# Filling the score operands by direct copies, moving unit 1's projections in an order list, and masks in fp32r: an attention and feed-forward block on one core

## The chip, the cores and the metric

The kernel runs on one core of one Trainium2 chip. The metric is the device time of one launch in microseconds. Five engines take part: TensorE (PE, matmuls; its weight loads are listed as PEld), VectorE (DVE), ScalarE (ACT), GpSimd (POOL) and SyncE (SP, which here only issues DMAs). Each works through its own instruction stream in order and meets the others at semaphores.

## What is computed

The input is x, 2 batches of 1024 tokens of 128 channels. Cut to what matters:

```
h = layernorm(x) * (1 + ca) + sa
q, k, v = split(h @ c_attn_w.T + b)            # 16 heads of 8 channels
q_lat, k_lat, v_lat = q @ q2l.T + b, k @ kv2l.T + b, v @ kv2l.T + b   # 32 latents per head
q_lat, k_lat = rope(q_lat), rope(k_lat)
att = softmax(mask((q_lat @ wqk.T + b) @ k_lat.T / sqrt(32)))         # causal, 1024 x 1024
x = x + ga * (((att @ v_lat) @ l2o.T + b) @ cproj.T + b)
h = layernorm(x) * (1 + cb) + sb
top half of the tokens by (h @ w_router): h += sigmoid(score) * (gelu(h @ W1 + b1) @ W2 + b2)
out = x + gb * h
```

## The kernel before

**Units.** The 2 batches x 16 heads are worked off as 8 units (`NU`) of 4 heads (`G`) of one batch. A unit's 1024 query positions are two halves of 512, half 1 (the later positions) first: `HALVES = [1, 0]`. The causal scores of a unit are 12 chunks (`CHUNKS`, `NC`), 8 for half 1 and 4 for half 0; a chunk is 128 keys by up to 512 queries by 4 heads. Per chunk PE writes transposed scores (L1286), ACT takes the exponential (L507), POOL zeroes the upper triangle in diagonal chunks (L762), and PE multiplies with the values (L1300), two chunks late.

**Maxima.** Softmax needs each row's maximum before the exponential. PE therefore computes the scores a second time in the other orientation, in 38 tiles a unit (`MAXES`, `max_scores`, L1261). In a tile on the diagonal a further matmul adds a mask: `identb` is its weights and `maskb` (minus 1e30 above the diagonal) its moving operand (L1265), both bf16. There are 22 such mask matmuls a unit, 176 in all. DVE reduces every tile (L899). After the 27 tiles of half 1 the negated maxima are split in two parts, transposed on PE (`turn`, L1274), copied by ACT and sent by a small DMA issued from ACT (`turned`, L529) into rows 96 and 97 of the query operand, so that the score matmul subtracts them itself. A unit's scores wait for this row (`row_in`).

**Operands.** Scores need fp32 accuracy from fp32r matmuls. Query and key latents are therefore split in a high and a low part, held in `parts` [128, 4, 1024]: queries high and low, keys high and low. The partition of `parts` is latent x 4 + head. The matmul wants `stack[unit % 2]` [128, 2, 2, 4, 512] (queries or keys, half, head, position), in which 96 partitions are three groups of 32 latents: high, high, low for the queries and high, low, high for the keys. Before the change two steps do this for each of the four quarters (queries or keys, half). `stage` (L380, L382) copies a quarter to device memory with two DMAs, 512 and 256 KB, and `load_keys`, `load_first_queries` (SP) or `load_queries` (ACT) read the 768 KB back in one DMA, a partition's 8 KB at a time, once the unit two before has finished its scores of that half.

**Making the parts of a unit.** s8, [96, 2, 1024], is read from device memory by three DMAs of 256 KB (`load_s8`, L363), each into 32 partitions. PE then projects it in 8 matmuls (`project`, L1241, PROJ 0 to 7), ACT evicts (L484), POOL applies rope (L682, L685) and makes the low part of the keys (L690), PE applies wqk (`map_q`, L1247), ACT and DVE make the two query parts (L492, L891), ACT the high part of the keys (`k_high`, L499). For units 2 to 7 this is done during the chunks of the unit two before (`PREP`). Unit 0 has its own code at the start. Unit 1's s8 exists only after `q8` has been stored to device memory (`store_q8`, 1 MB a block, four blocks; `q8` occupies the memory of `stack[1]`).

**The order around the change.** `PRE` is a list that PE, ACT and DVE all walk before the first chunk. It holds the first 31 maximum tiles of unit 0, and behind certain tile numbers, given in `BEHIND`, the projections, the wqk maps and other pieces of unit 1. `turn` stands behind tile 26 and the last 4 tiles follow it. PSUM banks go round in this order, eight banks in `PRE`, so PE can run up to eight entries ahead of the readers. `MAX_AT` gives the chunks over which a unit's maxima are spread. SP's stream is written out by hand: for each unit queries staged, the next s8, keys staged, keys loaded.

Of the kernel before, what the change touches and what calls it, by code (L numbers as in the profile page):

```python
# [18 lines left out]
F32 = mybir.dt.float32  # L19
F32R = mybir.dt.float32r  # L20
# [9 lines left out]
G = 4  # L30
# [79 lines left out]
MAX_AT = {0: (0, 2), 1: (2, NC - 1), **{v: (NC * (v - 1) + 1, NC * v - 1) for v in range(2, NU)}}  # L110
# [6 lines left out]
def plan():  # L117
# [20 lines left out]
    for g in range(NC * NU):  # L138
# [3 lines left out]
        for left, rest in ((4, [("scores", 0, t)]), (3, [JOBS.get((g, 0))] + [("scores", 1, t)]),  # L142
# [30 lines left out]
def adaln_block(nc, d, out):  # L173
    with ExitStack() as ctx:
# [19 lines left out]
        identb = sb("identb", [128, 128], BF16)  # L194
        maskb = sb("maskb", [128, 128], BF16)
# [120 lines left out]
        q_staged, k_staged = ([sem(f"{name}{h}") for h in range(2)] for name in ("q_staged", "k_staged"))  # L316
# [18 lines left out]

        staged = nc.dram_tensor("operands", [2, 2, 2, SR, G * 512], F32, kind="Internal").ap()
# [13 lines left out]
        def _(sp):  # L350
# [20 lines left out]
            def stage(u, a, half):  # L371
# [4 lines left out]
                if u >= 2:  # L376
                    sp.wait_ge((queries_in, keys_in)[a][half], 16 * (u - 1))
                landed = (q_staged, k_staged)[a][half]
                rows = staged[u % 2, a, half].rearrange("(s l) (j n) -> s (l j) n", s=3, j=G)
                sp.dma_start(rows[a:a + 2].rearrange("s p n -> p s n"),  # L380
                             parts[:, 2 * a:2 * a + 2, n].bitcast(F32)).then_inc(landed, 16)
                sp.dma_start(rows[2 - 2 * a], parts[:, 2 * a, n].bitcast(F32)).then_inc(landed, 16)  # L382

            def load_keys(u, half):
                sp.wait_ge(k_staged[half], 32 * (u + 1))
                if u >= 2:
                    sp.wait_ge(score_mm, 2 * (NC * (u - 2) + LAST[HALVES.index(half)] + 1))
                sp.dma_start(stack[u % 2][0:SR, 1, half].bitcast(F32).rearrange("p j n -> p (j n)"),
                             staged[u % 2, 1, half]).then_inc(keys_in[half], 16)

            def load_first_queries(u, half):
                sp.wait_ge(q_staged[half], 32 * (u + 1))
                sp.dma_start(stack[u % 2][0:SR, 0, half].bitcast(F32).rearrange("p j n -> p (j n)"),
                             staged[u % 2, 0, half]).then_inc(queries_in[half], 16)

            stage(0, 0, 1)
            stage(0, 1, 1)
            load_first_queries(0, 1)
            load_keys(0, 1)
            for i in BLOCKS[:2]:  # L400
                store_q8(i)
            stage(0, 1, 0)
            sp.wait_ge(q8_out[0], 32)
            load_s8(1)
            load_keys(0, 0)
            stage(0, 0, 0)
            load_first_queries(0, 0)
# [5 lines left out]
            for u in range(1, NU):  # L413
                for half in HALVES:
                    stage(u, 0, half)
                if u + 1 < NU:
                    load_s8(u + 1)
                if u == 1:
                    for half in HALVES:
                        load_first_queries(u, half)  # L420
                for half in HALVES:
                    stage(u, 1, half)
                for half in HALVES:
                    load_keys(u, half)
# [8 lines left out]
        def _(act):  # L433
# [75 lines left out]

            def load_queries(u, ph):  # L510
                half = HALVES[ph]
                act.wait_ge(q_staged[half], 32 * (u + 1))
                act.wait_ge(score_mm, 2 * (NC * (u - 2) + LAST[ph] + 1))
                act.dma_start(stack[u % 2][0:SR, 0, half].bitcast(F32).rearrange("p j n -> p (j n)"),
                              staged[u % 2, 0, half]).then_inc(queries_in[half], 16)
# [23 lines left out]
            def gelu(k, f):  # L539
                if k == 0 and f == 0:  # L540
                    for h in range(2):
                        act.wait_ge(k_staged[h], 32 * NU)
                        act.wait_ge(q_staged[h], 32 * NU)
# [84 lines left out]
            for kind, n, u in PRE:  # L628
                if kind == "turn":
                    turned(u, n)  # L630
# [8 lines left out]
            k_high(1, 0)  # L639
            for t in range(NU):  # L640
                for c in range(NC):
                    g = NC * t + c
                    for kind, n, u in STEPS[g]:
                        if kind == "scores":
# [6 lines left out]
                            if n == 1 and c in LAST and t + 2 < NU:  # L651
                                load_queries(t + 2, LAST.index(c))
# [471 lines left out]
        def _(pe):  # L1124
# [125 lines left out]
            def max_scores(v, m):  # L1250
# [6 lines left out]
                pe.wait_ge(keys_in[part], 16 * (v + 1))  # L1257
                pe.wait_ge(queries_in[HALVES[ph]], 16 * (v + 1))
# [279 lines left out]
```

## Time and profile before

| | us |
|---|---|
| median of 2 timed runs (463.7 and 465.12) | 464.41 |
| the profiled execution's own time | 459.05 |
| its span, first to last instruction | 457.3 |
| PE busy | 401.7 |
| DVE busy | 303.1 |
| ACT busy | 262.2 |
| POOL busy | 189.4 |
| mean granted TensorE clock | 0.947 |

Times inside the trace are counted from the start of the span. Matmuls are pipelined, so that a busy PE need not be at its peak. "SPq" and "ACTq" are the issue of a DMA on these engines; a DMA in the chain of waits is shown from issue to landing.

### The profile page before, as it was taken

What the parts mean: (1) busy time and instruction counts of PE and PEld (TensorE: products, weight loads), DVE (VectorE), ACT (ScalarE), POOL (GpSimd) and SP (SyncE); (2) the same over time, 40 slices, a digit from 0 to 9 for tenths busy, and PEclk for the clock granted to TensorE, in tenths of its full rate; (3) what the DMA queues carried; (4) which work ended last, traced back from release to release, by engine and by line L of the source; (5) the groups of instructions that cost most, each with busy time, mean ns of one, the idle gap of its engine ahead of it and who ended that gap; (6) DMA issues with size and microseconds to landing.
All of it is one profiled execution on the core that took longest, in us unless ns stands there. A gap on an engine that the chain in (4) does not pass through costs nothing.

```text
span 457.3 us, 7182 instructions
## 1 busy us (share of the span) xinstructions
PE 401.7 (88%) x2394; PEld 232.2 (51%) x2394; DVE 303.1 (66%) x667; ACT 262.2 (57%) x394; POOL 189.4 (41%) x195
## 2 busy tenths in 40 slices
PE   3797782799999999999999999999978998999786
PEld 2354342454655555465555546555555543475556
DVE  6789594267857766875776688577647970732683
ACT  3276340447666767766666776666625757836270
POOL 3300575333846468387654638465400234012000
PEclk9889795579999999999999999999979999999999
DMA  8178799912891594379159438912950000001001
GB/s 275 54 242 315 200 330 274 295 71 74 249 234 71 144 292 121 139 222 262 72 148 297 124 129 232 252 71 87 275 125 1 0 3 4 1 1 47 0 1 47
DMA packets 26803, 66.07 MB, mean 144 GB/s; under 512 B 2256, under 2 KB 7152, under 8 KB 23568
## 3 DMA queue, kind: packets, MB, share of 16 engines
q1 hardware_dynamic: 24144, 54.41, 38.8%
q10 hardware_dynamic: 2624, 11.21, 9.4%
q8 instruction: 20, 0.33, 0.3%
q14 instruction: 15, 0.12, 0.1%
HBM read 34.94 MB, written 30.41 MB: 143 GB/s over the span
## 4 chain that ended last, share of the span: by engine, by line
PE 65%; DMA 10%; DVE 9%; ACT 6%; issue 5%; POOL 2%; ACTq 1%; SPq 0%; DVEq 0%
PE ps L1261 16%; PE ps L1300 14%; PE ps L1286 13%; DVE pm L899 5%; PE ps L1379 3%; PE ps L1247 3%; PE ps L1265 3%; PE ps L1316 3%; DMA stack<-nmT 2%; PE ps L1241 2%; DMA extra<-in_vmap 2%; ACT probs L507 2%; DMA q_scratch<-stack 2%; DMA stack<-operands 2%; ACT rope L484 1%
## 5 line engine op out<-in xcount | busy, mean ns | idle before, releaser
L899 DVE TENSOR_REDUCE pm<-ps 128x1 f32<-128x512 f32 (+3 forms) x304 | 190.0, 657 | 85.8 <-PE ps L1265 67.0
L507 ACT ACTIVATE probs<-ps 128x1024 f32<-128x1024 f32 (+1 forms) x192 | 151.2, 811 | 100.2 <-PE ps L1286 99.4
L1261 PE MATMUL ps<-stack 96*128 96x512 f32 (+3 forms) x384 | 137.9, 406 | 19.3 <-DMA stack<-nmT 8.8
L1286 PE MATMUL ps<-stack 98*128 98x512 f32 (+3 forms) x384 | 115.7, 391 | 1.2 <-ACT probs L507 1.0
L1261 PEld LDWEIGHTS ps<-stack 96*128 96x128 f32 x384 | 71.2, 202 | 85.6 <-issue 77.4
L682 POOL TENSOR_TENSOR rope<-rope,tables 128x512 f32<-128x512 f32 x56 | 70.9, 1276 | 80.1 <-ACT rope L484 80.0
L762 POOL TENSOR_SCALAR_AFFINE_SELECT probs<-probs 128x512 f32<-128x512 f32 x64 | 40.9, 639 | 136.8 <-ACT probs L507 136.8
L1300 PE MATMUL ps<-probs,vu 128*32 128x512 f32 (+3 forms) x768 | 82.0, 499 | 2.5 <-ACT oc L537 2.4
L1286 PEld LDWEIGHTS ps<-stack 98*128 98x128 f32 x384 | 67.7, 198 | 15.9 <-issue 6.8
L484 ACT ACTIVATE rope<-ps,consts 128x512 f32<-128x512 f32 x56 | 38.0, 685 | 20.4 <-PE ps L1241 15.6
L1265 PE MATMUL ps<-maskb,identb 128*128 128x128 bf16 (+2 forms) x176 | 48.0, 273 | 0.0
L685 POOL TENSOR_TENSOR rope<-rope 128x512 f32<-128x512 f32 x28 | 35.8, 1277 | 2.2
L1241 PE MATMUL ps<-s,wsplit 96*128 96x512 f32 x64 | 28.9, 471 | 4.3 <-DMA s<-q_scratch 3.2
L1265 PEld LDWEIGHTS ps<-maskb,identb 128*128 128x128 bf16 x176 | 18.2, 104 | 26.5 <-issue 21.3
L1300 PEld LDWEIGHTS ps<-probs,vu 128*32 128x32 f32 x768 | 15.4, 108 | 20.4 <-issue 12.2
L690 POOL TENSOR_TENSOR parts<-rope,parts 128x512 fp32r<-128x512 f32 x14 | 17.9, 1279 | 3.6 <-ACT parts L499 3.6
L1247 PE MATMUL ps<-rope,weights 128*128 128x512 f32 x30 | 17.8, 677 | 1.7 <-DVE rope L1050 1.4
L891 DVE SCALAR_TENSOR_TENSOR parts<-ps,bqk,parts 128x512 fp32r<-128x512 f32 x16 | 12.0, 749 | 10.3 <-ACT parts L492 10.2
L492 ACT ACTIVATE parts<-ps,bqk 128x512 fp32r<-128x512 f32 x16 | 11.0, 688 | 13.0 <-PE ps L1247 12.6
L1241 PEld LDWEIGHTS ps<-s,wsplit 96*128 96x128 f32 x64 | 12.8, 206 | 8.5 <-DMA s<-q_scratch 3.3
L1316 PE MATMUL ps<-late,weights 128*128 128x512 f32 x32 | 15.2, 608 | 1.7 <-ACT late L575 0.9
L1379 PEld LDWEIGHTS ps<-w2g,parts 128*128 128x128 f32 x128 | 14.6, 192 | 1.6 <-issue 0.8
(161 smaller groups left out, 357.4 us busy)
## 6 DMA issues: line engine op xcount, KB each, us to landing
operands<-parts SPq DMA_DIRECT2D x32, 512.0 KB, 3.0
stack<-operands SPq DMA_DIRECT2D x20, 768.0 KB, 7.2
stack<-operands ACTq DMA_DIRECT2D x12, 768.0 KB, 7.0
operands<-parts SPq DMA_DIRECT2D x32, 256.0 KB, 3.4
s<-q_scratch SPq DMA_DIRECT2D x21, 256.0 KB, 4.7
q_scratch<-stack SPq DMA_DIRECT2D x4, 1024.0 KB, 9.2
xs<-in_x SPq DMA_DIRECT2D x4, 256.0 KB, 6.8
tables<-in_tables SPq DMA_DIRECT2D x1, 1024.0 KB, 7.0
```

The source lines that it names most:

```text
L484: nc.scalar.activation(rope_tile(u, a, half, rot), ps[:, BANK["proj", n, u], :], ACT.Identity, bias=bias).then_inc(proj_ev, 1)
L507: nc.scalar.activation(probs[:, c % RING, 2 * pair:2 * pair + 2, 0:w], E[pair][:, :, 0:w], ACT.Exp).then_inc(exp_done, 1)
L682: nc.gpsimd.tensor_tensor(r, r, table[:, 512 * half:512 * half + 512], ALU.mult).then_inc(rope_step, 1)
L685: nc.gpsimd.tensor_tensor(plain, plain, rotated, ALU.add).then_inc(rope_done, 1)
L762: nc.gpsimd.affine_select(out=p, in_=p, compare_op=ALU.is_ge, fill=0.0, base=0, pattern=[[0, G], [1, 128]], channel_multiplier=-1).then_in ...
L899: nc.vector.tensor_reduce(pm[v % 2][:, i // 4, i % 4, j:j + heads, part], ps[:, BANK["max", m, v], 0:heads * w].rearrange("p (j n) -> p j ...
L1241: mm(bank_free("proj", n, u), wsplit[:, 2 * a + rot, :], s8[:, a, 512 * half:512 * half + 512], start=True, stop=True).then_inc(proj_mm, 1)
L1247: mm(bank_free("wqk", ph, u), wqk, rope_tile(u, 0, half, 0), start=True, stop=True).then_inc(wqk_mm, 1)
L1261: ins = mm(bank[:, j, :], st[0:SR, 0, i // 4, j0 + j, 128 * (i % 4):128 * (i % 4) + 128], st[0:SR, 1, part, j0 + j, 0:w], start=(j == 0), ...
L1265: ins = mm(bank[:, :, w - 128:w], identb[:], maskb[:].rearrange("p (o n) -> p o n", o=1).to_broadcast([128, heads, 128]), start=False, sto ...
L1286: ins = mm(E[pair][:, n, 0:w], st[0:SR + 2, 1, k // 4, j, 128 * (k % 4):128 * (k % 4) + 128], st[0:SR + 2, 0, q, j, off:512], start=True, ...
L1300: ins = mm(O[32 * j:32 * j + 32, off:512], vu[t % 2][:, k, j, :], probs[:, c % RING, j, 0:w], start=(k == 0), stop=(c in LAST), skip_group ...
```

## The change

The two steps over device memory become one: three DMAs of 256 KB copy a quarter from `parts` straight into the three groups of 32 partitions of `stack`. ACT issues none of them any more. `parts` may be overwritten only when these copies have landed, and the copies may start only when the unit two before has released the stack. SP's order for units 2 to 7 is: the next s8, then queries half 1, keys half 1, keys half 0, queries half 0. In `PRE` unit 1's pieces move, `k_high(1, 0)` now stands ahead of `turned` on ACT, unit 1's maxima begin one chunk later, and identity and mask are stored as fp32r.

```diff
-MAX_AT = {0: (0, 2), 1: (2, NC - 1), ...}
+MAX_AT = {0: (0, 2), 1: (3, NC - 1), ...}
-BEHIND = {3: [("proj", 0, 1), ("proj", 1, 1)], 4: [("proj", 2, 1), ("proj", 3, 1)], 6: [("rows", 1, 0)], 8: [("rows", 2, 0)],
-          10: [("wo", 0, 0)], 13: [("wqk", 0, 1)], 14: [("proj", 4, 1)], 15: [("proj", 5, 1)],
-          19: [("wqk", 1, 1)], 20: [("proj", 6, 1)], 21: [("proj", 7, 1)], NM_END[0] - 1: [("turn", 0, 0)]}
+BEHIND = {2: [("rows", 1, 0)], 4: [("rows", 2, 0)], 6: [("proj", 0, 1), ("proj", 1, 1)], 7: [("proj", 2, 1), ("proj", 3, 1)],
+          9: [("wo", 0, 0)], 15: [("wqk", 0, 1)], 16: [("proj", 4, 1)], 17: [("proj", 5, 1)],
+          21: [("wqk", 1, 1)], 22: [("proj", 6, 1), ("proj", 7, 1)], NM_END[0] - 1: [("turn", 0, 0)]}
-        identb = sb("identb", [128, 128], BF16)
-        maskb = sb("maskb", [128, 128], BF16)
+        identb = sb("identb", [128, 128], F32R)
+        maskb = sb("maskb", [128, 128], F32R)
@@ SP: stage, load_keys, load_first_queries go; this comes
+            def stack_up(u, a, half):
+                n = slice(512 * half, 512 * half + 512)
+                for done in ((qH_done, qL_done), (kH_done, kL_done))[a]:
+                    sp.wait_ge(done, 2 * u + HALVES.index(half) + 1)
+                if u == 1:
+                    for out_done in q8_out:
+                        sp.wait_ge(out_done, 32)
                 if u >= 2:
                     sp.wait_ge(score_mm, 2 * (NC * (u - 2) + LAST[HALVES.index(half)] + 1))
+                for s in range(3):
+                    part = 2 * a + (s == 1 + a)
+                    sp.dma_start(stack[u % 2][32 * s:32 * s + 32, a, half].bitcast(F32).rearrange("p j n -> p (j n)"),
+                                 parts[:, part, n].bitcast(F32)).then_inc((queries_in, keys_in)[a][half], 16)
@@ SP's stream
+            stack_up(0, 0, 1); stack_up(0, 1, 1); store_q8(1); store_q8(0); stack_up(0, 1, 0)
+            load_s8(1); stack_up(0, 0, 0); store_q8(2); store_q8(3); w2g; wait for q8_out[1]
             for u in range(1, NU):
-                for half in HALVES:
-                    stage(u, 0, half)
-                if u + 1 < NU:
+                if u > 1 and u + 1 < NU:
                     load_s8(u + 1)
+                for a, half in ((0, 1), (0, 0), (1, 1), (1, 0)) if u == 1 else ((0, 1), (1, 1), (1, 0), (0, 0)):
+                    stack_up(u, a, half)
+                    if u == 1 and (a, half) == (0, 0):
+                        load_s8(2)
@@ ACT: q_high, k_high (and gelu's first wait), load_queries gone
-                    act.wait_ge(q_staged[half], 32 * u)
+                    act.wait_ge(queries_in[half], 48 * u)
-                    act.wait_ge(k_staged[half], 32 * u)
+                    act.wait_ge(keys_in[half], 48 * u)
                 if kind == "turn":
+                    k_high(1, 0)
                     turned(u, n)
@@ PE: max_scores
-                pe.wait_ge(keys_in[part], 16 * (v + 1))
-                pe.wait_ge(queries_in[HALVES[ph]], 16 * (v + 1))
+                pe.wait_ge(keys_in[part], 48 * (v + 1))
+                pe.wait_ge(queries_in[HALVES[ph]], 48 * (v + 1))
```

(The four lines of SP's stream up to the loop are written short; each call stands on its own line in the code.)

## Rows read from the trace of the kernel before

**Rows 1.** The page, PE's busy tenths in 40 slices of the span (11.4 us each).

```profile
PE   3797782799999999999999999999978998999786
```

**Rows 2.** Busy time by stretch: bounds, length, engines, granted clock, DMA share, GB/s.

```profile
50.00:57.00 7.00, 7.00 (x19) 3.58 (x17) 3.03 (x5) 3.12 (x5) 5.84 (x5) 0.51 0.67 185
...
83.20:98.00 14.80, 14.65 (x42) 9.71 (x42) 7.20 (x13) 7.69 (x9) 7.64 (x6) 0.51 0.56 155
...
126.70:166.50 39.80, 38.45 (x236) 21.23 (x236) 28.63 (x52) 27.15 (x41) 22.71 (x22) 1.00 0.58 168
```

**Rows 3.** Chain that ended last, 33 to 84 us: start, duration, what.

```profile
33.94 8.94 DMA q_scratch<-stack
...
44.23 5.38 DMA s<-q_scratch
...
71.74 10.88 DMA stack<-nmT
...
83.22 0.66 PE ps L1261
```

**Rows 4.** DVE in order of time, 46 to 71 us; brackets: idle before, releaser.

```profile
46.18 2.34 DVE L899 TENSOR_REDUCE pm<-ps 128x4 f32<-128x512 f32 x4
51.10 0.56 DVE L899 TENSOR_REDUCE pm<-ps 128x1 f32<-128x384 f32 x1 [2.58 <-PE ps L1265]
...
57.77 1.29 DVE L899 TENSOR_REDUCE pm<-ps 128x1 f32<-128x512 f32 x2 [0.97 <-PE ps L1265]
...
66.07 4.26 DVE L899 TENSOR_REDUCE pm<-ps 128x1 f32<-128x512 f32 x7
...
70.80 0.17 DVE L914 TENSOR_TENSOR nms<-nm,nms 128x16 fp32r<-128x16 f32 x1
```

**Rows 5.** POOL in order of time, unit 1's four ropes: first, third, end of fourth.

```profile
51.08 2.50 POOL L682 TENSOR_TENSOR rope<-rope,tables 128x512 f32<-128x512 f32 x2 [34.65 <-ACT rope L484]
...
61.31 2.50 POOL L682 TENSOR_TENSOR rope<-rope,tables 128x512 f32<-128x512 f32 x2 [2.60 <-ACT rope L484]
...
67.72 1.26 POOL L685 TENSOR_TENSOR rope<-rope 128x512 f32<-128x512 f32 x1
```

**Rows 6.** Busy time by stretch, for the DMA rate (last number) at full queues.

```profile
37.00:43.00 6.00, 3.67 (x11) 1.30 (x11) 5.83 (x13) 3.26 (x6) 0.00 (x0) 1.00 1.03 399
45.00:49.00 4.00, 1.46 (x12) 1.11 (x10) 3.52 (x7) 1.19 (x2) 0.00 (x0) 1.00 0.98 208
...
76.00:80.00 4.00, 0.00 (x0) 0.00 (x0) 0.00 (x0) 0.00 (x0) 2.63 (x1) 0.50 1.02 255
```

**Rows 7.** The page, DMA issues: KB each, median us from issue to landing.

```profile
operands<-parts SPq DMA_DIRECT2D x32, 512.0 KB, 3.0
stack<-operands SPq DMA_DIRECT2D x20, 768.0 KB, 7.2
```

**Rows 8.** PE in order of time, 157 to 163 us: maximum tiles and masks.

```profile
157.83 0.61 PE L1261 MATMUL ps<-stack 96*128 96x128 f32 x4
...
162.34 0.44 PE L1261 MATMUL ps<-stack 96*128 96x384 f32 x1
162.63 0.23 PE L1265 MATMUL ps<-maskb,identb 128*128 128x128 bf16 x1
162.66 0.59 PE L1286 MATMUL ps<-stack 98*128 98x384 f32 x2
```

**Rows 9.** The page, weight loads of tiles and of masks: busy, mean ns.

```profile
L1261 PEld LDWEIGHTS ps<-stack 96*128 96x128 f32 x384 | 71.2, 202 | 85.6 <-issue 77.4
...
L1265 PEld LDWEIGHTS ps<-maskb,identb 128*128 128x128 bf16 x176 | 18.2, 104 | 26.5 <-issue 21.3
```

**Rows 10.** Waits over the whole span: us in total, times, longest.

```profile
PEld ps L1261 <- DMA stack<-operands: 3.7, 4, 2.0
```

**Rows 11.** PE in order of time: last scores of unit 0.

```profile
128.13 0.64 PE L1286 MATMUL ps<-stack 98*128 98x128 f32 x4
```

**Rows 12.** Chain that ended last: the second wqk map during unit 1.

```profile
148.72 1.01 PE ps L1247 x2
```

More of the change, by code:

```diff
@@ L109 @@
 NM_PRE = NM_END[0] + 4
-MAX_AT = {0: (0, 2), 1: (2, NC - 1), **{v: (NC * (v - 1) + 1, NC * v - 1) for v in range(2, NU)}}
+MAX_AT = {0: (0, 2), 1: (3, NC - 1), **{v: (NC * (v - 1) + 1, NC * v - 1) for v in range(2, NU)}}
 STEP_COST, COPY_COST, HIGH_COST, JOB_COST, LATE_COST, MAX_COST = 400, 600, 600, 650, 800, 90
@@ L315, in adaln_block @@
         keys_in, queries_in = ([sem(f"{name}{h}") for h in range(2)] for name in ("keys_in", "queries_in"))
-        q_staged, k_staged = ([sem(f"{name}{h}") for h in range(2)] for name in ("q_staged", "k_staged"))
         row_in, vu_done = [sem(f"row_in{h}") for h in range(2)], sem("vu_done")
@@ L369, in store_q8 @@
                 sp.dma_start(scratch[:, :, n], q8[:, :, n].bitcast(F32)).then_inc(q8_out[i // 2], 16)
-            def stage(u, a, half):
+            def stack_up(u, a, half):
                 n = slice(512 * half, 512 * half + 512)
@@ L375, in stage @@
                     sp.wait_ge(done, 2 * u + HALVES.index(half) + 1)
[L376 to L385, printed above, removed]
+                if u == 1:
+                    for out_done in q8_out:
+                        sp.wait_ge(out_done, 32)
                 if u >= 2:
                     sp.wait_ge(score_mm, 2 * (NC * (u - 2) + LAST[HALVES.index(half)] + 1))
[L388 to L399, printed above, removed]
+                for s in range(3):
+                    part = 2 * a + (s == 1 + a)
+                    sp.dma_start(stack[u % 2][32 * s:32 * s + 32, a, half].bitcast(F32).rearrange("p j n -> p (j n)"),
+                                 parts[:, part, n].bitcast(F32)).then_inc((queries_in, keys_in)[a][half], 16)
+            stack_up(0, 0, 1)
+            stack_up(0, 1, 1)
             for i in BLOCKS[:2]:
                 store_q8(i)
-            stage(0, 1, 0)
+            stack_up(0, 1, 0)
             sp.wait_ge(q8_out[0], 32)
             load_s8(1)
-            load_keys(0, 0)
-            stage(0, 0, 0)
-            load_first_queries(0, 0)
+            stack_up(0, 0, 0)
             for i in BLOCKS[2:]:
@@ L413, in _ @@
             for u in range(1, NU):
-                for half in HALVES:
-                    stage(u, 0, half)
-                if u + 1 < NU:
+                if u > 1 and u + 1 < NU:
                     load_s8(u + 1)
[L418 to L424, printed above, removed]
+                for a, half in ((0, 1), (0, 0), (1, 1), (1, 0)) if u == 1 else ((0, 1), (1, 1), (1, 0), (0, 0)):
+                    stack_up(u, a, half)
+                    if u == 1 and (a, half) == (0, 0):
+                        load_s8(2)
             od = out.rearrange("b (t p) c -> p (b t) c", p=128)
@@ L508, in exps @@
                                      ACT.Exp).then_inc(exp_done, 1)
[L510 to L515, printed above, removed]
             def turned(v, ph):
@@ L541, in gelu @@
                     for h in range(2):
-                        act.wait_ge(k_staged[h], 32 * NU)
-                        act.wait_ge(q_staged[h], 32 * NU)
+                        act.wait_ge(keys_in[h], 48 * NU)
+                        act.wait_ge(queries_in[h], 48 * NU)
                 act.wait_ge(f1_mm, FT * k + f + 1)
@@ L638, in _ @@
                     rows_out(n)
-            k_high(1, 0)
             for t in range(NU):
@@ L650, in _ @@
                             exps(t, c, n)
-                            if n == 1 and c in LAST and t + 2 < NU:
-                                load_queries(t + 2, LAST.index(c))
                             if n == 0 and c == COPY_STEP[0] and t < NU - 1:
```

1 line of the change is left out of this document (removed).

## The prediction

> **What bounds the kernel now.** I read the slices of the page first, then the busy times by stretch, the chain that ended last, and at its two weak places the engines in order of time.
>
> PE is busy for nine tenths and more of nearly every slice from about 91 us on [rows 1]. A whole unit takes 39.80 us of which PE is busy 38.45, at the full clock of 2.4 GHz, while DVE (28.63), ACT and POOL have room and the DMA engines are busy 0.58 of the time [rows 2]. So from there on only what TensorE itself is spared comes back in the end. What the change does to the transfers pays there only where PE waited for them: 3.7 us in four waits, by the weight loads [rows 10].
>
> Ahead of it lies a start in which PE is not the bound. The chain goes through the store of q8 (issued 33.94, landed 42.88), the read of unit 1's s8 (landed 49.61), and the row of negated maxima (issued 71.74, landed 82.62), after which the first scores run at 83.22 [rows 3]. Between them stand DVE's 27 reductions. DVE starts them at 46.18 but is idle four times before 58 us, of which the first (2.58) and the last (0.97) stand in the rows and all four add up to 6.2 [rows 4]: PE sat behind unit 1's projections, which wait for s8, and then ran the stretch from 50 to 57 us at 0.51 of the clock, the 1.2 GHz level [rows 2]. From 57.77 DVE is never idle, and 512-column tiles follow each other every 4.26 / 7 = 0.61 us. Everything by which the first scores come sooner should stay to the end, since what follows is PE's own work.
>
> **The order in `PRE`: 5.2 us.** Seven tiles now stand ahead of the first projection. They are over 4 us of DVE work (2.34 for the first four [rows 4]), and PE may run eight entries ahead, so s8 may land as late as now and DVE still has tiles. Without the idle 6.2 us the split maxima, ready at 70.97 now [rows 4], would be ready at 64.8, and the row could be issued 0.77 later, as now, at 65.5.
>
> What is late next is POOL, because `k_high(1, 0)` stands ahead of the row on ACT and needs unit 1's fourth rope. POOL begins at 51.08, 1.5 after s8 has landed, and two ropes back to back take 67.72 + 1.26 - 61.31 = 7.67, so four take 15.3; today it also waits 2.6 between the second and the third [rows 5], which the earlier wqk maps should cover. s8 comes sooner: q8's second store takes 8.94 from issue to landing [rows 3], but its two blocks of 1.05 MB are 5.3 at 399 GB/s [rows 6]; the rest is the read-back ahead of it, which goes. I take 2.5 sooner, s8 at about 47. Then PE's own work sets the first projection (seven tiles and two row products, begun about 1.5 ahead of DVE's first reduction, some 4.5 in all), at about 49, and POOL begins at 50.3, ends at 65.6; `k_high` (about 0.6) and the copy bring the row's issue to 66.5. That is 5.2 less than 71.74. Bounds: 6.2 if POOL is no hindrance, 4 if s8 lands as now and POOL starts at 51.1 with a stall of half a microsecond.
>
> **The row's landing: 6.4 us.** It takes 10.88 now [rows 3]. Ahead of it SP's stream has the staging of two query quarters (1.57 MB), s8 (0.79 MB) and two read-backs (1.57 MB), which begin once DVE has made the last query part, just before its last seven tiles at 66.07 [rows 4]. At the rates of the three kinds, 399, 208 and 255 GB/s [rows 6], these are 3.9 + 3.8 + 6.2 = 13.9 us of work, until 80: the row, landed at 82.62, came out near their end. After the change one quarter and s8 are ahead of it, 1.57 MB; that part is then made five tiles before DVE's end at about 64, so they begin at 61.5.
>
> No row shows a copy from SBUF to 32 partitions of SBUF. The nearest from below is the s8 read, 208 GB/s [rows 6], which also fills groups of 32 partitions but comes from device memory; from above the write out of SBUF, 399. I take 208, by the destination: 3.8 us for a quarter. With 399 it would be 2.0 and the row another 2 us sooner. The Trainium skill, page "SBUF — State Buffer", section on the DMA port swizzle, speaks against the change: 32 neighbouring partitions reach only 8 of the 16 ports, and partitions 32 to 63 the same 8. By its port rate (an estimate from that page) a quarter would be 3.6 us. The rate of rows 6 agrees with it.
>
> Two such loads (two times 3.8) end at 69.1, so the row lands near 71: 4.5 after its issue. Bounds: 3.0, what a small write takes [rows 7], and 10.88. Gain 10.88 - 4.5 = 6.4. The first scores then start 0.6 later, at 71.6 instead of 83.2.
>
> **The masks: 2 us.** A tile of 384 columns ends at 162.78, the mask at 162.86, and the two score matmuls of 384 columns behind it at 163.25 [rows 8]. From tile end to their end are 0.47; two times 384 columns at 2.4 GHz are 0.32, with the 0.015 a matmul that back-to-back ones lose 0.35. The bf16 mask thus costs 0.12 to 0.13, though its 128 columns are 0.05. Matmuls in fp32r of 128 columns come one every (0.61 - 0.28) / 3 = 0.11 [rows 8], with 0.28 for one alone, a little over the bf16 mask's 0.23 (with 0.23 it would be 0.13 and nothing gained). As fp32r the mask should cost 0.11 or, behind a long tile which hides its weight load, less: 0.015 to 0.025 saved, times 128 of the 176 masks (the 128-column ones), 1.9 to 3.2; the 48 wider ones change nothing. I take 2, as not every place is bound by PE; the bounds are 3.2 gained and the loss of the third rival.
>
> **The rest: 0.5 us.** PE's waits for stack loads, at most 3.7 in all [rows 10], mostly go, since a load takes 7.2 after a staging write of 3.0 [rows 7] and a direct copy has one landing instead of two. Most of these waits lay over other stalls. A quarter is three issues as before (two writes and a read), so SP's time is the same; ACT is spared 12 issues. The DMA engines have 3.15 MB a unit to write at 399, the same to read at 255 and s8, 7.9 + 12.3 + 3.8 = 24.0 us, which is 0.60 of a unit and fits the 0.58 seen [rows 2]; afterwards 15.1 + 3.8 = 18.9.
>
> New waits are hidden, I think. `parts` is now held until the copy has landed, and the copy of the queries of half 0, last in SP's order, waits for the unit's last scores, done at 128.8 [rows 11]. Two quarters at 3.8 and some 3 for issue and landing give 139.4; the next write to that part comes behind the wqk map that ends at 149.7 [rows 12]. That leaves 10 us. If it went, ACT would stand at `q_high` with the exponentials queued behind it, and PE behind these. That unit 1's maxima begin a chunk later moves the same work within a unit, and I cost it at nothing, as PE is the bound there.
>
> **Sum.** 5.2 + 6.4 + 2 + 0.5 = 14.1. The profiled execution took 459.05 and becomes 445; the median of the timed runs is 5.4 above it, and from 464.41 the forecast is 450.3. Its own range: the row between 3.0 and 7 us, the order between 4 and 6.2, the masks 0 to 3.2, gives 446 to 454.5. A difference under 2% (9.3 us) is what a measurement of this kernel can't well tell from none.
>
> **Rivals.**
>
> The row still lands late, or ACT issues it late. It keeps taking 10.88 after its issue, because the keys' copies are issued about then and join it. For it: it was overtaken by transfers issued near it before. Against it: their bytes are halved. Then 5.2 + 2.5 = 7.7 remain: 456.7, within 454 to 460. A POOL chain 4 us later ends in the same place.
>
> The clock comes back sooner. From 83.2 to 98 PE ran 14.8 us at 0.51 of the clock, busy 14.65, where ACT has 7.69 of work [rows 2]. At the full clock that stretch is bound by ACT and shrinks by up to 7. For it: PE's idle time ahead of the first scores is shorter, since the row lands sooner. Against it: even so PE ran slow for the whole stretch, and it still idles some microseconds before. With half of the 7 the time is 446.8; 443 with all of it.
>
> The masks' weight loads come on the path, and the kernel gets slower. They take 104 ns in bf16 and 202 in fp32r [rows 9]; if all 176 differences show, they cost 17.2, and 464.41 - 12.1 + 17.2 = 469.5. It decides against the change from 0.19 us a mask. Against it: fp32r matmuls with such loads come every 0.11 us [rows 8], so the loads overlap. The Trainium skill, page "TensorE: Matmul & The Clock Gate", section on the weight-path modes, has this rival as a rule: the fast weight load serves 128 columns of a type that is not FP32. The 104 against 202 agrees; what it costs the stream it does not say.
>
> The copies into 32 partitions are slow. At 100 GB/s a quarter takes 7.9: two quarters delay q8 to 47.8, s8 lands at 59.5, POOL's chain ends at 76, and the row, behind two more quarters and s8, lands near 93: 10 us later than now, 472. It turns against the change below about 130 GB/s. Against it stands 208 [rows 6].
>
> **Chances.** Forecast 0.54, row late 0.22, clock 0.13, mask loads 0.06, slow copies 0.05. The range 443 to 459 leaves out the last two and the edges of the others. Faster by over 2% (below 455.1): nearly all of the forecast and of the clock case, a little of the late row, 0.68. Slower by over 2% (above 473.7): part of the slow copies, 0.03. Within 2%: 0.29.
>
> **What would show it.** DVE idle by less than 1 us in all between 46 and 58; `k_high(1, 0)` on ACT at about 65.6 and the row's issue within 1 us behind it; the row landing 4 to 5 later and the first scores near 71.6; s8 landing before 49; a DMA share near 0.48 in a unit, and a quarter landing within 6 us; a unit of 39.4 to 39.6 us instead of 39.8, a mask and its successor 0.02 closer. It is wrong if ACT stands at `k_high` or `q_high` for microseconds, if units grow, or if the first scores stay behind 76.

## The result, and the profile after

The changed kernel took 504.25 us (median; 501.47 to 506.64) beside 463.5 for the kernel before on the same chip: ratio 1.0896, 95% interval 1.0852 to 1.094. That is slower by 9%, where 450.3 was forecast. Times given are medians of all timed executions, while ratios and their intervals compare only the undisturbed (fast) executions of each kernel, so a ratio is not the quotient of the two medians. The profiled execution took 504.41 with a span of 502.7, 45.4 more than before's 457.3.

Where the 45.4 us lie is read from the start of each unit's first score matmul. The first one comes 8.0 later, and the seven intervals from unit to unit grow from 46.1, five of 39.8 and 46.2 to 48.0, 44.6, 47.6, 47.3, 47.5, 47.6 and 46.1, together 37.3 more. What follows the last unit's first scores takes 82.2 in both.

The page of the changed kernel: PE's busy tenths and granted clock by slice, what HBM moved, and issues with KB each and median us to landing.

```profile
PE   3897652799889959996998799699968898999886
...
PEclk9799675589999978996999599969987999999999
...
HBM read 9.77 MB, written 5.24 MB: 30 GB/s over the span
...
stack<-parts SPq DMA_DIRECT2D x96, 256.0 KB, 9.5
```

PE's row now has a dip near the start of most units where [rows 1] had nines, and the clock's row dips with it. The read-back is gone, but a copy needs 9.5 us to land, three times a staging write [rows 7]. The waits over the whole span name who is late (total, times, longest):

```profile
PE ps L1255 <- DMA stack<-nmT: 23.2, 5, 4.9
PE ps L1230 <- DMA stack<-nmT: 12.5, 1, 12.5
```

What is late is the row of maxima, once at the start (12.5) and then ahead of the first scores of units 2 to 6, and not a copy. Around the start of unit 2, SP, ACT and PE in order of time:

```profile
168.70 13.48 SPq L380 DMA_DIRECT2D stack<-parts  x12
...
172.70 0.65 ACTq L500 DMA_DIRECT2D stack<-nmT  x1
...
184.38 1.22 PE L1255 MATMUL ps<-stack 98*128 98x512 f32 x2 [4.74 <-DMA stack<-nmT]
```

At 168.7 SP begins the twelve copies for unit 3. Six of them are issued by 172.4, when half 1 of the operands is free, and the other six from 178.4 on, when half 0 is. ACT sends the row that unit 2's first scores need at 172.70, behind the first six, and PE stands for 4.74 until it has landed, 11.6 after its issue (11.64 in the chain). Busy times by stretch, columns as in [rows 2]:

```profile
168.70:187.00 18.30, 13.19 (x89) 8.38 (x81) 8.99 (x18) 8.24 (x14) 10.29 (x11) 0.89 1.00 125
...
184.40:186.80 2.40, 2.40 (x6) 1.62 (x6) 0.00 (x0) 1.16 (x2) 0.00 (x0) 0.50 1.04 125
186.80:197.10 10.30, 10.08 (x51) 7.54 (x50) 4.75 (x8) 6.42 (x9) 6.54 (x6) 0.69 0.77 93
...
187.10:234.40 47.30, 41.64 (x236) 25.88 (x236) 28.53 (x51) 27.12 (x41) 26.31 (x24) 0.90 0.62 86
```

The DMA engines are full (share 1.00) and move 125 GB/s. The prediction took 208. Behind PE's stand the clock is at 0.50, the 1.2 GHz level, and averages 0.69 over the next 10 us. The last line is a stretch of one unit's length, with the 236 matmuls of the 39.80 in [rows 2]. It is 7.5 longer: PE's idle time is 4.3 more (5.66 against 1.35), and its work 41.64 - 38.45 = 3.2 more, at the lower clock.

The chain of waits through the start, beside [rows 3]:

```profile
33.91 10.33 DMA q_scratch<-stack
...
46.81 7.84 DMA s<-q_scratch
...
75.88 14.79 DMA stack<-nmT
...
91.22 0.66 PE ps L1230
```

s8 lands at 54.65 instead of 49.61, the row is issued at 75.88 instead of 71.74 and takes 14.79 instead of 10.88.

### The profile page after: what moved, and what is told of

It is laid out like the page before. It is cut to its first block, busy times and chain, and to the rows that moved or that the text cites. A ratio compares the mean times of both kernels' runs of the same rounds, so it can differ in the third digit from the quotient of the medians.

```text
span 502.7 us, 7162 instructions
## 1 busy us (share of the span) xinstructions
PE 417.1 (83%) x2394; PEld 260.1 (52%) x2394; DVE 304.2 (61%) x667; ACT 263.6 (52%) x394; POOL 189.9 (38%) x195
## 4 chain that ended last, share of the span: by engine, by line
PE 62%; DMA 20%; DVE 8%; issue 5%; ACT 4%; ACTq 1%; SPq 0%; DVEq 0%
PE ps L1230 15%; DMA stack<-nmT 14%; PE ps L1255 14%; PE ps L1269 12%; PE ps L1210 3%; DVE pm L868 3%; PE ps L1216 3%; PE ps L1348 3%; PE ps L1234 3%; PE ps L1285 3%; DMA q_scratch<-stack 2%; DMA extra<-in_vmap 2%; DMA s<-q_scratch 2%; ACT probs L485 1%; PE ps L1314 1%
## 5 line engine op out<-in xcount | busy, mean ns | idle before, releaser
L1230 PE MATMUL ps<-stack 96*128 96x512 f32 (+3 forms) x384 | 139.0, 410 | 18.4 <-DMA stack<-nmT 12.5
L1255 PE MATMUL ps<-stack 98*128 98x512 f32 (+3 forms) x384 | 119.8, 403 | 27.1 <-DMA stack<-nmT 23.2
L1230 PEld LDWEIGHTS ps<-stack 96*128 96x128 f32 x384 | 76.7, 214 | 82.2 <-issue 74.9
L1255 PEld LDWEIGHTS ps<-stack 98*128 98x128 f32 x384 | 71.4, 209 | 45.2 <-DMA stack<-nmT 24.4
L1269 PE MATMUL ps<-probs,vu 128*32 128x512 f32 (+3 forms) x768 | 84.5, 513 | 2.7 <-ACT oc L508 2.7
L1234 PE MATMUL ps<-maskb,identb 128*128 128x128 f32 (+2 forms) x176 | 49.4, 281 | 0.0
L1234 PEld LDWEIGHTS ps<-maskb,identb 128*128 128x128 f32 x176 | 38.1, 216 | 2.7 <-issue 0.5
L1210 PE MATMUL ps<-s,wsplit 96*128 96x512 f32 x64 | 31.4, 512 | 6.9 <-DMA s<-q_scratch 5.7
L1210 PEld LDWEIGHTS ps<-s,wsplit 96*128 96x128 f32 x64 | 14.3, 231 | 15.1 <-issue 6.0
L1216 PE MATMUL ps<-rope,weights 128*128 128x512 f32 x30 | 19.0, 720 | 1.5 <-DVE rope L1019 1.3
```

The source lines that it names most:

```text
L1210: mm(bank_free("proj", n, u), wsplit[:, 2 * a + rot, :], s8[:, a, 512 * half:512 * half + 512], start=True, stop=True).then_inc(proj_mm, 1)
L1216: mm(bank_free("wqk", ph, u), wqk, rope_tile(u, 0, half, 0), start=True, stop=True).then_inc(wqk_mm, 1)
L1230: ins = mm(bank[:, j, :], st[0:SR, 0, i // 4, j0 + j, 128 * (i % 4):128 * (i % 4) + 128], st[0:SR, 1, part, j0 + j, 0:w], start=(j == 0), ...
L1234: ins = mm(bank[:, :, w - 128:w], identb[:], maskb[:].rearrange("p (o n) -> p o n", o=1).to_broadcast([128, heads, 128]), start=False, sto ...
L1255: ins = mm(E[pair][:, n, 0:w], st[0:SR + 2, 1, k // 4, j, 128 * (k % 4):128 * (k % 4) + 128], st[0:SR + 2, 0, q, j, off:512], start=True, ...
L1269: ins = mm(O[32 * j:32 * j + 32, off:512], vu[t % 2][:, k, j, :], probs[:, c % RING, j, 0:w], start=(k == 0), stop=(c in LAST), skip_group ...
```

## The experiments

**Which part of the change costs.** Three kernels, each the kernel before with one part of the change.

```diff
 copies_only: stack_up, its SP order and the waits on queries_in/keys_in; PRE, MAX_AT and bf16 masks as before
 order_only:  BEHIND, MAX_AT and k_high(1, 0) ahead of turned; staging and bf16 masks as before
 masks_only:  identb, maskb BF16 -> F32R
```

> The kernel before with the direct copies alone: old order in the list, unit 1's maxima from chunk 2, masks in bf16. If the copies are the cause, most of the 45 us of the span stay: units of about 47 us instead of 39.8, the time near 505. If the new order or the fp32r masks share the blame, it is clearly below, 480 to 495.

Measured: 511.09, ratio 1.1143 (1.107 to 1.1216). First scores came 7.5 later than before, and the intervals were 50.7, five of 47.6 to 48.0, and 46.2. So the copies alone cost all of the loss, and somewhat more than it.

> The kernel before with the new order alone (BEHIND, MAX_AT and the place of k_high), staging over device memory kept. My prediction's first term: the row issued 4 to 5 us earlier, first scores 4 to 5 us earlier or more, the time 458 to 460 against 463.5. The rival: s8 lands too late as before and the row still lands behind the read-backs, then 462 to 464.

Measured: 453.31, ratio 0.9873 (0.9805 to 0.9941). The time came out below both cases, though its trace, which is of its slowest execution (457.05), has the row issued at 72.21 and the first scores at 84.4, no sooner than before.

> The kernel before with identity and mask in fp32r alone. The prediction's third term: 0 to 3 us faster, 2 as the middle, units of 39.4 to 39.6 us. The rival, weight loads of 0.2 us on the path: up to 17 us slower.

Measured: 462.47, ratio 0.997 (0.9901 to 1.0039). A full unit in its trace:

```profile
133.00:172.65 39.65, 38.29 (x238) 23.07 (x236) 28.62 (x51) 27.16 (x41) 24.08 (x23) 1.00 0.60 175
```

That is 39.65 against 39.80 [rows 2], 0.15 for 22 masks. In the timed runs masks_only can't be told from no change.

**What a copy costs by itself.** The kernel before, with copies added behind its last output. Each set, of three copies of 256 KB unless said otherwise, is waited for ahead of the next.

```diff
+for g in range(3):                                       # A
+    sp.dma_start(group(g, 0, 0), P[:, g, one])           # 128 partitions x 2 KB -> 32 x 8 KB
+landed(3)
+...                                                      # B to K
```

> The kernel before, with copies measured one kind after another behind its last output, each kind twice. All are of 256 KB in packets of 2 KB unless said otherwise, three at a time and then awaited. A: from 128 partitions to groups of 32 partitions of SBUF, as the change does. B: the same, three times into partitions 0 to 31. C: 128 partitions to 128 partitions within SBUF. D: 128 partitions to device memory. E: device memory to groups of 32 partitions, 8 KB each. F: 768 KB from device memory to 96 partitions. G: 32 to 32 partitions within SBUF, 8 KB each. H: two groups from SP and the third twice from ACT at once. I: six copies as in A, and about 2 us behind the first the row of maxima from ACT. J: the row beside six writes as in D. K: the row alone. A: 6.2 us of flow and 2 more to the landing (126 GB/s, as in the profile after). If 32 partitions as the target are the cause, B is like A or slower, C and D flow in 2.0 us (400 GB/s), and E is slow as well. If the cause is that both ends lie in SBUF, C is as slow as A and E and F are faster. If it is that four source partitions write to one at a time, G is fast and A slow. H at over 126 GB/s in all if the two sets of ports work side by side. I: if the row waits for all that was issued before it, it lands 12 us or more after its issue, in J within 5, in K within 2.

SP in order of time: each line is one set, and the next line begins when it has landed.

```profile
454.65 1.92 SPq L449 DMA_DIRECT2D late<-parts  x3
462.84 1.84 SPq L453 DMA_DIRECT2D late<-parts  x3
470.97 1.81 SPq L457 DMA_DIRECT2D probs<-parts  x3
474.72 1.32 SPq L461 DMA_DIRECT2D operands<-parts  x3
478.18 1.25 SPq L466 DMA_DIRECT2D late<-operands  x3
483.56 0.30 SPq L469 DMA_DIRECT2D late<-operands  x1
488.69 1.96 SPq L473 DMA_DIRECT2D probs<-late  x3
```

A (three groups of 32) takes 8.19 and B (one group thrice) 8.13, but C (128 partitions to 128 inside SBUF) 3.75, D (128 to device memory) 3.46, E (device memory to 32 partitions) 5.38 and G (32 to 32 inside SBUF, L473) 5.87. So what makes A slow is neither SBUF as source and target (C) nor 32 target partitions alone (E, G). Two copies from SP and at the same time two from ACT into partitions 64 to 95 moved 128 GB/s, where A moved 127: a second target region and a second issuing engine gained nothing.

The last sets (I, J, K) show how the row of maxima queues. Alone, its first packet ends 1.29 us after its issue and its last 1.72. Issued 1.93 behind the first of six copies, which SP issues about 0.64 apart, its first packet ends after 6.74 and its last after 7.8; beside six writes to device memory they are 2.17 and 2.97. During the wait behind the copies:

```profile
509.60:516.50 6.90, 0.00 (x0) 0.00 (x0) 0.00 (x0) 0.01 (x1) 0.00 (x0) 0.50 1.07 124
```

In these 6.9 us the engines moved 856 KB, 3.3 copies: the row came out about when the three to four copies issued ahead of it were done, though another engine had issued it. The Trainium skill, page "DMA: Bandwidth & Descriptors", section on queues, rings and completion order, says that a DMA engine takes turns between the queues it has work for, a packet from each, and that such a packet is typically 9 to 17 descriptors. If a descriptor is one of the 128 pieces of a copy, eight for each of 16 DMA engines, the row should by that rule have begun after one to two copies (an estimate from that page). It took 5.45 us longer than alone, which is 2.6 copies at 126 GB/s; the trace agrees only if the packets were longer than that.

> The kernel before, and behind its last output further copies, each set of three of 256 KB measured by itself, twice. First (A) the three copies of the changed kernel again: 128 partitions of 2 KB into 32 partitions of 8 KB, 8.2 us in the run before. Then five variants that each take one property away: (L) 32 partitions to 32 partitions inside SBUF, but cut into pieces of 2 KB; (M) device memory into 32 partitions in pieces of 2 KB; (N) 128 rows of 2 KB of device memory into 32 partitions, four rows to each; (O) 128 partitions into 64; (Q) 32 partitions of 8 KB into 128 partitions of 2 KB. Theory 1, the piece size: whatever has pieces of 2 KB and ends in 32 partitions takes about 8 us, so L, M and N all take 8, while with pieces of 8 KB the same targets took 5.4 and 5.9. Theory 2, four source partitions to one target partition inside SBUF: only A is slow; L about 5.9, M and N about 5.4. Theory 3, few target partitions: O lies halfway between 8.2 and 3.75 (about 6) and Q, which has 128 targets, takes about 4 to 6.

```profile
462.01 1.90 SPq L448 DMA_DIRECT2D late<-parts  x3
470.16 2.22 SPq L452 DMA_DIRECT2D probs<-parts  x3
476.39 1.84 SPq L456 DMA_DIRECT2D probs<-q_scratch  x3
482.55 1.83 SPq L460 DMA_DIRECT2D late<-q_scratch  x3
488.39 1.91 SPq L465 DMA_DIRECT2D probs<-parts  x3
496.57 2.50 SPq L470 DMA_DIRECT2D probs<-late  x3
502.72 1.91 SPq L448 DMA_DIRECT2D late<-parts  x3
```

A took 8.15, L (32 to 32 in pieces of 2 KB) 6.23, M (device memory to 32, pieces of 2 KB) 6.16, N (the same from 128 rows) 5.84, O (128 to 64) 8.18 and Q (32 to 128) 6.15. Theory 1 falls: the piece size costs at most 0.8 (M against E). Theory 3 falls too: with 64 targets it is no faster than with 32. Theory 2 as put had only A slow, and O, with two source partitions to a target, is as slow. What is left is a wider form of it, two or four source partitions poured into one target inside SBUF: only A, B and O have that, and only they are slow. Why they are is open.

**Why a slow copy costs each unit 7 us.** The copies of a unit are 12 x 262 KB / 126 GB/s = 25.0 us, with s8 28.8, still less than a unit of 39.8. So the loss is either the row that queues behind them, or their time itself, or SP's order of waits. In row_first SP holds back part of a unit's copies until the row for the unit about to start has landed. For units 2 to 7 that part is the last nine of the twelve, not the last six as was expected, because keys half 1 come second there; for unit 1 it is the last six. And in the changed kernel six copies stood ahead of the row, not twelve.

```diff
 def stack_up(u, a, half):
+    if u >= 1 and (a, half) == (1, 1):
+        sp.wait_ge(row_in[1], 16 * u)
```

> The changed kernel with one more wait: from unit 1 on SP issues the last six copies of a unit (k_low and the product parts) only when the row of that unit's maxima has landed, so that the row's transfer stands behind six copies at most instead of twelve. Theory 1, the loss of each unit is the row that queues behind copies: the row then lands within 3 to 5 us of its issue, the scores of units 2 to 7 start without the wait of 4.9 us, the clock stays up, and the interval from unit to unit falls from 47.5 to 40 to 42 us; with the start as it is, 465 to 475 us. Theory 2, the copies slow the unit by what they take in themselves (DMA engines, the ports of SBUF), wherever the row stands: the intervals stay at 47 and the time at about 500. A third case lies between them: the copies that are issued later land too late for the unit's first scores, and the wait comes back as one for the stack; then the interval is 43 to 47 and the wait named before the first score is for a copy.

Measured: 482.03, ratio 1.053 (1.0465 to 1.0595). By the spans, 479.2 against 502.7, about half of the 45.4 us comes back. The intervals are 45.2, 42.5, four of 44.0 to 44.5 and 47.1. That is nearest to the third case, with the wait for a copy not at the first scores but 6.6 us behind them, at the following unit's maximum tiles. Its waits, the chain at the start of unit 2, and the copies issued behind the row:

```profile
PE ps L1232 <- DMA stack<-parts: 21.9, 6, 4.2
...
PE ps L1232 <- DMA stack<-nmT: 5.6, 1, 5.6
```
```profile
165.99 4.47 DMA stack<-nmT
...
172.38 6.84 DMA stack<-parts
179.22 0.04 issue
179.26 0.66 PE ps L1232 x4
...
170.53 6.38 SPq L382 DMA_DIRECT2D stack<-parts  x9
```

The row lands in 4.47, and what is late next are the copies for the following unit's maxima. A wait that holds back fewer copies was not tried. At the start the row was most of the loss: its wait falls from 12.5 to 5.6, and the tile behind it from 91.22 to 84.47, still 1.25 later than before.

In the next two, issues and waits stay where they are and the volume shrinks. From unit 2 on they leave out all but one row of the second and third group, or of the third alone, so these parts of the operands keep old values.

```diff
 for s in range(3):
+    rows = 32 if u < 2 or s < 1 else 1        # third_volume;  s < 2: two_thirds_volume
-    sp.dma_start(stack[u % 2][32 * s:32 * s + 32, ...], parts[:, part, n])
+    sp.dma_start(stack[u % 2][32 * s:32 * s + rows, ...], parts[0:4 * rows, part, n])
```

> The changed kernel, but from unit 2 on the second and third group of each stack are cut to one row of 8 KB, so that of the twelve copies of a unit four are whole and eight nearly empty: a third of the volume, the same twelve issues with the same waits, in the same places of SP's order. The two correction products of the scores then use old low parts for units 2 to 7; that part of the computation is left wrong. Theory 1, the copies' own time is the loss (twelve at 126 GB/s are 25 us of an interval, and the row and the last copies stand behind them): four take 8.3 us, the row lands within 4 us of its issue, and the intervals from unit 2 to unit 7 fall from 47.5 to 39.7 to 40.5 us; with the start as in the changed kernel, about 470 us. Theory 2, the order of issues and waits on SP is the loss (the row's due time, the wait for the parts): intervals stay near 47, time near 500.

Measured: 463.72, ratio 1.0109 (1.0077 to 1.014).

> As the run with a third of the volume, but only the third group of each stack is cut to one row from unit 2 on: two thirds of the volume, 16.6 us of copies in each unit; the product with the low part of the keys uses old values, which is left wrong. If the loss grows steadily with the volume, the intervals are 42 to 44 us and the time about 485. If it is a threshold (copies hidden as long as the last lands ahead of the next unit's first scores), they are at 40 as with a third, and the whole loss comes from the last third; then about 470 us.

Measured: 466.94, ratio 1.0153 (0.9976 to 1.033). A unit of third_volume, then the clock's row on the page of two_thirds_volume and a unit of it:

```profile
136.00:175.60 39.60, 38.22 (x238) 23.02 (x237) 28.55 (x51) 27.14 (x40) 23.20 (x23) 1.00 0.23 50
```
```profile
PEclk9999776559999999999999999999999999997999
```
```profile
135.40:175.40 40.00, 38.62 (x242) 23.29 (x239) 29.02 (x55) 27.15 (x40) 23.01 (x23) 1.00 0.48 75
```

The five full intervals from unit 1 on are 39.65 to 39.67 with a third and 39.9 to 40.0 with two thirds, and in both the clock is up from about 104 us on through these units. SP's order of waits is therefore no cause, and the loss is a threshold: 16.7 us of copies a unit are hidden (unit 2's row has its last packet end 6.0 after its issue), 25 are not (10.0). The times in the trace of the changed kernel say where the threshold lies for the row. It is issued 4.0 us behind the first copy, and the scores are due 6.8 later in the kernel before (issued 162.94, unit 2's first scores 169.71), together 10.8. The six copies ahead of it take 12.5 at 126 GB/s, and the four full ones of two thirds 8.3. The start, which both leave as in the changed kernel, still costs them 7.0 and 7.3 us.

**What staging can do.** The change's other two parts, with the staging of before.

```diff
 order_masks: order_only and masks_only together
 order_masks_swap, on SP, u == 1:
+    stage(u, 1, half)             # ahead of load_first_queries(1), not behind
 early_store, further, in SP's first part:
+    store_q8(2); store_q8(3)      # ahead of load_first_queries(0, 0), which waits
+    w2g                           # behind unit 1's loads
```

> The kernel before with the new order at the start and the masks in fp32r, but the staging by way of device memory kept. Each alone gave 0.987 and 0.997. If the two are independent, the product, 0.984, so about 456 us where before takes 463.5, with first scores at 82 to 83 us; if the order's gain was only a different clock in the last interval, 0.99 to 1.0. It is the changed kernel without its copies: if the copies make the whole loss, this one is 48 us shorter than the changed kernel (504.3).

Measured: 455.57, ratio 0.9902 (0.9835 to 0.9969), as the product had it, and 48.7 below the changed kernel, which has only the copies more. The row was issued at 68.45 and the first scores came at 73.7, ten earlier than before (83.8), but unit 0 then took 49.7: PE waited 4.9 for stack loads.

> The same as the kernel with order and masks, and on SP the two loads of unit 1's first-pass queries stand behind the staging of its second tensor instead of ahead of it. In the run with the new order alone the row's transfer was issued at 72.2 us and landed only at 82, behind transfers that SP had issued before it. Theory 1, the row waits for the transfers that stand in the engines' queues ahead of it: with less ahead of it it lands by 77 to 79, the first scores begin 3 to 5 us earlier and the time is 451 to 453 us. Theory 2, the row's own transfer takes its 8 to 10 us whatever stands ahead: first scores as before and the same time within 1 us, or slightly later because the loads of queries land later.

Measured: 451.88, ratio 0.9891 (0.9826 to 0.9956). Neither theory holds as put: the row's last packet ended 3.5 and 3.6 after its issue in order_masks and in this kernel, because the profiled execution of order_masks had already issued it (68.45) ahead of s8 (68.67) and the read-backs. The times of the two kernels are not told apart.

> The kernel with the new order, the fp32r masks and the moved loads of queries, staging kept, with two further moves on SP: the store of the second half of the projected queries and keys (2 MB, ready at 45.6 us, issued there at 55.3 behind a wait) stands ahead of that wait, and the two loads of the feed-forward weights (0.5 MB) stand behind unit 1's loads. Theory: the transfer engines have nothing to do from 54 to 56 us and are then full until 93 us, and unit 1's first-pass tiles wait for the last load (landed 91.2); 5 to 6 us of transfers leave that stretch, the load lands 4 to 6 us earlier, unit 0's interval falls from 49 to 45 to 47 us and the time to 447 to 449. Rival: the load that unit 0 itself needs next now stands behind the 2 MB and lands as much later, so the same time or 1 to 3 us more.

Measured: 447.14, ratio 0.9703 (0.9583 to 0.9822), in the range of the theory. The DMA engines between 46 and 66 us, order_masks_swap first, then early_store:

```profile
46.00:56.00 10.00, 7.15 (x34) 5.05 (x33) 8.01 (x17) 3.89 (x8) 3.70 (x3) 1.00 0.68 179
56.00:66.00 10.00, 6.21 (x19) 3.42 (x19) 9.95 (x17) 4.31 (x7) 9.84 (x9) 0.93 0.99 327
```
```profile
46.00:56.00 10.00, 7.46 (x37) 5.36 (x35) 7.26 (x16) 4.20 (x8) 2.64 (x3) 1.00 0.98 320
56.00:66.00 10.00, 6.23 (x19) 3.42 (x19) 9.95 (x18) 4.30 (x7) 9.84 (x9) 1.00 0.80 272
```

The transfers move into the gap, the first scores stay at 75.3, and unit 0 takes 45.8 instead of 49.0.

> The same kernel as the run with the early store, in five rounds on whatever chip comes, since its interval there (0.958 to 0.982) straddled what counts as no change. If the gain is the 8 us from the first scores and the 4 us of unit 0's interval that its trace showed, the ratio is 0.970 to 0.976, some 448 us; if that job flattered it, as its kernel before spread from 456 to 474, it is 0.98 to 0.985 and not told from the kernel with order, masks and moved loads (0.989).

Measured: 450.96 beside 463.16, ratio 0.976 (0.9698 to 0.9822). It lies at the edge of the first band, with an interval that reaches into the second. So this kernel is faster than the kernel before, by 2 to 3% in both runs, though not surely by more than 2%; both times are far below the changed kernel's 504.25.

## Why the prediction was wrong

Direction and size were both wrong: 14 us of gain were forecast, and 45 of loss measured in the profiled executions. The range given, 446 to 454.5, was also narrower than its own bounds, which add up to 446.6 and 456.0; that decided nothing here. By its steps:

**The rate of a copy, the first step that failed.** "No row shows a copy from SBUF to 32 partitions of SBUF"; the prediction took 208 GB/s by the destination and 399 as the other bound. Set A runs at 127. I had called 208 the nearest row from below, and nothing made it a lower bound: it shares the destination with the copy but not the source, and A is slower than anything with either property alone. The port rule of the Trainium skill ("SBUF — State Buffer", section on the DMA port swizzle) agreed with 208 and was taken as confirmation. It fits the sets of 5.4 to 6.2 us, which have 32 partitions at one end or at both. It also fits that O gains nothing over A, since by that page 64 partitions reach the same 8 ports. But it does not give A, which takes a third to a half longer than those.

**New waits are hidden: the second failure, and the larger one.** 37.3 of the 45.4 us lie in the units, where every case of mine, the slow-copy rival included, had no price. That rival put the turning point at about 130 GB/s and 10 us at the start for 100 GB/s. The start cost 8.0 at 127, but there was nothing in it for the units. My check was that the DMA engines' work of a unit fits in a unit (24.0 before, 18.9 after), and at 126 GB/s it would still have fitted, 28.8 of 39.8. What counts is how much of it may begin only when the unit two before releases the stack, and what is due behind it. Before, only the read-back (12.3 us, an estimate from [rows 6]) stood there, since staging writes need no stack. After, all twelve copies do, 25 us almost without a gap, six on the release of each half. The row for the unit about to start is due inside the first six, and the first maximum tiles of the unit after it are due behind them. The volume runs show the threshold between 16.7 and 25 a unit, and row_first that the row is not the only thing that comes late. Of the 37.3 us, 23.3 are waits for the row, 4.5 to 4.9 ahead of each of units 2 to 6, and 2.6 a stand ahead of unit 1; nearly all of the rest is PE's work at the lower clock behind the waits of units 2 to 5. At the 208 that I took the block would have been 15.1, under the threshold: that the units would then have stayed as they were is an inference, from volume in place of rate.

**The order in `PRE`, 5.2 us.** Forecast: DVE idle less than 1 us from 46 to 58, `k_high` at 65.6, the row issued at 66.5. In the changed kernel DVE is idle 6.60 and 0.80, `k_high` runs at 72.66 and the row goes at 75.88:

```profile
56.48 0.69 DVE L868 TENSOR_REDUCE pm<-ps 128x1 f32<-128x512 f32 x1 [6.60 <-PE ps L1234]
57.98 1.33 DVE L868 TENSOR_REDUCE pm<-ps 128x1 f32<-128x512 f32 x2 [0.80 <-PE ps L1234]
```

s8 landed 5 later instead of 2.5 sooner: q8's store took 10.33 instead of 8.94 and the read of s8 7.84 instead of 5.38, with copies issued ahead of both. With staging kept the order alone gained, 0.987 in time or 5.9 of 461.0 us, near the 5.2 forecast. That it gained where the prediction said is not shown. In the trace of order_masks the row is issued 3.3 sooner, but in the trace of the order alone at 72.21, no sooner. There, unit 0's interval is 1.1 shorter (45.0) and the last one 3.1 (43.1), and of the latter 1.7 is lost again in a longer tail. The same pair of a short last interval and a long tail stands in the traces of two_thirds_volume and early_store_again, so it is no mark of the order.

**The row's landing, 6.4 us.** It took 14.79, 3.9 more than before. As the prediction had it, what was issued ahead of it set its landing (six copies from 65.25, s8, and by its issue three of six more from 73.92), but at 138 GB/s over the stretch. In order_masks, where it was issued ahead of such transfers, its last packet ended after 3.5. There the next wait appeared, which I had not named: unit 1's stack loads.

**The masks, 2 us.** The gain was 0.15 a unit, so some 7 ns a mask in place of 15 to 25, or 1.2 us in all, too small for the timed runs. The rival of the masks' weight loads did not come: they take 216 ns each in the changed kernel, and the unit of masks_only is no longer for them.

**The rest, 0.5 us.** PE's loads waited for no copy any more, as forecast, but for the row; any gain is lost in the new waits.

The rival of the clock went the other way: it stayed at 0.50 for the 10.3 us behind the first scores, and fell again for some 10 us at each of the five waits ahead of units 2 to 6.

## What to carry to other kernels

A transfer of a shape that no row shows has no lower bound from rows that share only one of its ends; measure it alone first, or let the range reach well below the slowest of them (here 127 GB/s against 208). When a double transfer becomes a single one, ask what the intermediate copy decoupled: sum the transfer time that starts behind a buffer's release and stands ahead of the next small, urgent transfer, and compare it with the time until that one is due, not with the whole period. Transfers that are ready and stand behind a wait in a handwritten queue are worth moving before any of them is removed: with the new order and masks such moves made the kernel 2 to 3% faster, against 1% for order and masks alone, with all bytes kept.

## What the runs showed of the hardware

Copies inside SBUF that gather two or four partitions into one took 8.13 to 8.19 us for 768 KB with landing, in all three such sets (127 GB/s for A), against 3.75 for 128 to 128 and 6.15 for one partition spread over four. A 16 KB transfer issued by ACT behind four copies that SP had issued had its first packet done after 6.74 us, against 1.29 alone. PE's clock went to 0.50 behind a stand of 4.74 us in steady work, but stayed at 1.00 in the full units of third_volume and two_thirds_volume, where PE waited for no row. The length of a stand alone does not tell: in the changed kernel one of 2.64 (ahead of unit 1's first scores) left the clock at 1.00, and in the kernel before one of 1.80 (at 333.2) was followed by 6.8 us at 0.50.
